# Grouped query attention: steps or batches walked innermost, eight banks for four chunks, projection weight split at another place

## What was changed

Four things are changed.

- The columns that a write of queries or outputs walks: `qbuf` is kept as batch, head, step where it was batch, step, head, and the innermost loop of the copies walks steps or batches where it walked batches or heads. The causal mask follows.
- Chunks 0 to 3 get banks 4 and 5, 6 and 7, 0 and 1, 2 and 3. The projection's first two tiles go to banks 6 and 7, then 0 and 1 as before, and the order of the calls on all three engines follows.
- `WprojHi` lies over the place of `WoutHi`, and the split of the projection weight is called earlier: on ScalarE ahead of the second batch of queries, on VectorE after the last tile's normalisation.
- The residual tiles `z3_all` are made in two parts of four, around `c_low` of the last tile.

```diff
--- before.py
+++ after.py
@@ -130,7 +130,7 @@
         lin = feat[:, 0:D]
         attnHi = over("attnHi", "scratch", 0, [REP, ROWS])
         attnLo = over("attnLo", "stream", 8192, [REP, ROWS])
-        WprojHi = over("WprojHi", "stream", 12288, [REP, D])
+        WprojHi = over("WprojHi", "WoutHi_place", 0, [REP, D])
         WprojLo = over("WprojLo", "late", 4096, [REP, D])
 
         hot_last = [over(f"hot_last{i}", "late", 4096 + i * ROWS, [ROWS]) for i in range(2)]
@@ -249,11 +249,16 @@
                 return self[k]
 
         s = Sems()
+        PROJ_BANK = (6, 7, 0, 1, 0, 1, 0, 1)
         LAST_BANK = (0, 1, 2, 3, 4, 6, 5, 7)
 
+        def out_bank(c, q):
+
+            return bank[(4, 6, 0, 2)[c] + q]
+
         def outputs_t(c, q):
 
-            return bank[4 + 2 * (c % 2) + q][:, :].rearrange("p (b s j) -> p b s j", b=8, j=REP)
+            return out_bank(c, q)[:, :].rearrange("p (b j s) -> p j s b", b=8, j=REP)
 
         def wait(eng, name, n):
 
@@ -286,7 +291,7 @@
 
         def attn_cols(attnT, c, q):
 
-            return attnT[:, :, :].rearrange("p j (s c i q) -> p c q i s j", s=S, c=CH, q=2)[:, c, q]
+            return attnT[:, :, :].rearrange("p j (s c i q) -> p c q j s i", s=S, c=CH, q=2)[:, c, q]
 
         def groups(t):
 
@@ -705,14 +710,12 @@
             def weighted(c):
                 if c == 0:
                     pe.wait_ge(s["d_ve"], CH)
-                if c >= 2:
-                    pe.wait_ge(s["d_lo"], 2 * (c - 1))
                 pe.wait_ge(s["d_te"], c + 1)
                 for m in range(CP // 2):
                     for o in range(2):
                         for q in range(2):
                             rows, out_rows = slice(GK * q, GK * q + GK), slice(GK * o, GK * o + GK)
-                            last = nc.tensor.matmul(bank[4 + 2 * (c % 2) + q][out_rows, m * P:(m + 1) * P],
+                            last = nc.tensor.matmul(out_bank(c, q)[out_rows, m * P:(m + 1) * P],
                                                     probT[rows, c, m, out_rows], Vrows[rows, c, 2 * m + o, :],
                                                     start=True, stop=True)
                 last.then_inc(s["d_pv"], 1)
@@ -724,10 +727,10 @@
                         pe.wait_ge(s["d_rows_even"], c - 1)
                     else:
                         pe.wait_ge(s["d_rows"], 2 * c + q + 1 if c < 2 else c + 3)
-                    transposes(bank[4 + 2 * (c % 2) + q], orows[c % 2][q]).then_inc(s["d_ot"], 1)
-
-            prob_t(0), prob_t(1), weighted(0), prob_t(2), weighted(1), prob_t(3), weighted_t(0), weighted_t(1)
-            weighted(2), weighted(3), weighted_t(2), weighted_t(3)
+                    transposes(out_bank(c, q), orows[c % 2][q]).then_inc(s["d_ot"], 1)
+
+            prob_t(0), prob_t(1), weighted(0), prob_t(2), weighted(1), prob_t(3), weighted_t(0), weighted(2)
+            weighted_t(1), weighted(3), weighted_t(2), weighted_t(3)
 
 
             pe.wait_ge(s["w_lo"], 5 * DK + 6 + REP)
@@ -762,11 +765,13 @@
                 if step < NT:
                     r = step
                     wait(pe, "e_h", r - 1)
+                    if r == 0:
+                        pe.wait_ge(s["d_lo"], 4)
                     for part, (rows, weights) in enumerate(((attnHi, WprojHi), (attnHi, WprojLo), (attnLo, WprojHi))):
                         if r == 0 and part == 2:
                             pe.wait_ge(s["d_lo"], 2 * CH)
                         for j in range(REP):
-                            last = nc.tensor.matmul(bank[r % 2][:, :], rows[:, j, r * P:(r + 1) * P], weights[:, j, :],
+                            last = nc.tensor.matmul(bank[PROJ_BANK[r]][:, :], rows[:, j, r * P:(r + 1) * P], weights[:, j, :],
                                                     start=(part == 0 and j == 0), stop=(part == 2 and j == REP - 1))
                     last.then_inc(s["e_p"], 1)
                 if step == NT:
@@ -952,9 +957,15 @@
             def cq(batch, j):
 
                 wait(act, "c_mm", 6 * batch + j + 1)
-                dst = qbuf[:, 0:4096].rearrange("p (b s j) -> p j s b", s=S, j=REP)[:, j, steps(batch), :]
-                src = (psA0, psA1)[j % 2][:, 0:(4 - batch) * P].rearrange("p (s b) -> p s b", b=B)
+                dst = qbuf[:, 0:4096].rearrange("p (b j s) -> p j b s", s=S, j=REP)[:, j, :, steps(batch)]
+                src = (psA0, psA1)[j % 2][:, 0:(4 - batch) * P].rearrange("p (s b) -> p b s", b=B)
                 nc.scalar.activation(dst, src, ACT.Copy).then_inc(s["c_qe"], 1)
+
+            def weights_late():
+                act.wait_ge(s["wlate_in"], 16)
+                act.wait_ge(s["b_w"], NT)
+                for j in range(REP):
+                    copy(WprojHi[:, j, :], WprojT[:, j, :], "w_hi")
 
             act.wait_ge(s["vecs_in"], 16)
             nc.scalar.activation(btmp[:, :], vec[:, V_BETA:V_BETA + 1], ACT.Identity, bias=vec[:, V_BETA + 1:V_BETA + 2]
@@ -1007,7 +1018,7 @@
             zt(1), b1(n), zt(2), zt(3), b2v(n), b2(n)
             act.wait_ge(s["a_o"], NT)
             cq(0, 0), zt(4), cq(0, 1), b3(n), zt(5), cq(0, 2), b5(n), cq(0, 3), zt(6)
-            cq(1, 0), cq(1, 1), zt(7), cq(1, 2), cq(1, 3)
+            weights_late(), cq(1, 0), cq(1, 1), zt(7), cq(1, 2), cq(1, 3)
 
 
             def values(c):
@@ -1028,21 +1039,16 @@
             def rows(c, halves):
                 act.wait_ge(s["d_pv"], c + 1)
                 for q in halves:
-                    copy(orows[c % 2][q], bank[4 + 2 * (c % 2) + q][:, :], "d_rows")
+                    copy(orows[c % 2][q], out_bank(c, q)[:, :], "d_rows")
 
             def outs(c):
                 for q in range(2):
                     act.wait_ge(s["d_ot"], 2 * c + q + 1)
                     nc.scalar.activation(attn_cols(attnHi, c, q), outputs_t(c, q), ACT.Copy).then_inc(s["d_hi"], 1)
 
-            def weights_late():
-                act.wait_ge(s["wlate_in"], 16)
-                for j in range(REP):
-                    copy(WprojHi[:, j, :], WprojT[:, j, :], "w_hi")
-
             values(1), values(0), exps(0), values(3), exps(1), values(2), prob_t(0), exps(2), prob_t(1), exps(3)
-            prob_t(2), rows(0, (0, 1)), weights_late(), prob_t(3), rows(1, (0, 1)), outs(0), outs(1)
-            rows(2, (1,)), rows(3, (1,)), outs(2), outs(3)
+            prob_t(2), rows(0, (0, 1)), prob_t(3), rows(1, (0, 1)), outs(0)
+            rows(2, (1,)), outs(1), rows(3, (1,)), outs(2), outs(3)
 
             for r in range(NT):
                 act.wait_ge(s["e_t"], r + 1)
@@ -1370,10 +1376,10 @@
                 for w in range(2):
                     last = spread_heads((keyB, valB)[w], kv_last[:, w, :], 2)
                 last.then_inc(s["d_keys"], 1)
-                dst = qbuf[:, 0:4096].rearrange("p (b s j) -> p j s b", s=S, j=REP)[:, :, steps(2), :]
+                dst = qbuf[:, 0:4096].rearrange("p (b j s) -> p j b s", s=S, j=REP)[:, :, :, steps(2)]
                 for i, ps in enumerate((psB0, psB1)):
                     dve.wait_ge(s["c_last"], 2 + i)
-                    pair = ps.rearrange("p (j h s b) -> p j h s b", j=2, h=2, b=B)
+                    pair = ps.rearrange("p (j h s b) -> p j h b s", j=2, h=2, b=B)
                     at = dst[:, 2 * i:2 * i + 2]
                     link(v.tensor_copy(at, pair[:, :, 0]))
                     last = v.tensor_tensor(at, pair[:, :, 1], at, ALU.add)
@@ -1449,12 +1455,19 @@
             weights_c(4, 6), b_state(n), c_low(4), c_z(6), b_div(n), c_low(5), b_lin_low(n), c_low(6)
             dve.wait_ge(s["a_o"], NT)
             ckv(0, 0), b_out(n), c_norm(n), ckv(0, 1), c_keep(n), c_z(n)
-            c_low(n)
-
-            for r in range(NT):
-                last = v.tensor_scalar(z3_all[:, r, :], x_all[:, r, :], kept[:, r, 0:1], kept[:, r, 1:2], ALU.subtract, ALU.mult)
-            last.then_inc(s["e_z3"], 1)
-
+            def weights_late():
+                for j in range(REP):
+                    dve.wait_ge(s["w_hi"], 5 * DK + 6 + j + 1)
+                    v.tensor_tensor(WprojLo[:, j, :], WprojT[:, j, :], WprojHi[:, j, :].bitcast(F32), ALU.subtract
+                                    ).then_inc(s["w_lo"], 1)
+
+            def residual(tiles):
+
+                for r in tiles:
+                    v.tensor_scalar(z3_all[:, r, :], x_all[:, r, :], kept[:, r, 0:1], kept[:, r, 1:2], ALU.subtract, ALU.mult
+                                    ).then_inc(s["e_z3"], 1)
+
+            weights_late(), residual(range(4)), c_low(n), residual(range(4, NT))
             ckv(1, 0), ckv(1, 1), last_heads()
 
             def scaled(c):
@@ -1473,7 +1486,7 @@
 
             def rows(c):
                 dve.wait_ge(s["d_pv"], c + 1)
-                v.tensor_copy(orows[c % 2][0], bank[4 + 2 * (c % 2)][:, :]).then_inc(s["d_rows_even"], 1)
+                v.tensor_copy(orows[c % 2][0], out_bank(c, 0)[:, :]).then_inc(s["d_rows_even"], 1)
 
             def outs(c):
                 for q in range(2):
@@ -1481,14 +1494,8 @@
```

(14 more changed lines are left out.)

## The program it belongs to

```python
ln1 = _layernorm(hidden_states, ln1_weight, ln1_bias)
qkv = jnp.einsum('sbh,oh->sbo', ln1, qkv_weight)
# 16 query heads of 32; 4 key and value heads, each shared by rep = 4 query heads
scores = jnp.einsum('qbhd,kbhd->bhqk', q, k) * scale
scores = jnp.where(causal, scores, -1e30)
attn = jax.nn.softmax(scores, axis=-1)
attn_out = jnp.einsum('bhqk,kbhd->qbhd', attn, v).reshape(S_, B_, H_)
proj_out = jnp.einsum('sbh,oh->sbo', attn_out, proj_weight)
hidden_after_attn = hidden_states + proj_out
ln2 = _layernorm(hidden_after_attn, ln2_weight, ln2_bias).reshape(-1, H_)
# then router, top 2 of 16 experts, two matmuls per expert
```

## Where the time went without the edit

| what | before |
| --- | --- |
| measured, median of 3 runs | 701.38 us |
| the profiled execution: its time | 701.39 us |
| the profiled execution: its span | 699.3 us |
| TensorE busy, whole span | 657.6 us (94%) |
| 306 to 327 us: TensorE busy, VectorE busy, ScalarE busy | 20.23, 15.25, 5.93 us of 21 |
| 327 to 337 us, scores and softmax: TensorE busy | 7.29 us of 10, granted clock 0.99 |
| 337 to 358 us, outputs: TensorE, VectorE, ScalarE busy | 13.45, 15.63, 14.94 us of 21, granted clock 0.76 |
| 358 to 386 us, projection and router | TensorE 27.27 us of 28, granted clock 1.00 |
| 411 us to the end, experts | TensorE 279.84 us of 289, granted clock 0.99 |

### Its profile

The page is one execution under the profiler, slowest core; times in us unless marked ns, Lnnn a source line. Parts: engine busy times, 40 slices in busy tenths (PEclk is TensorE's granted clock), DMA queues, the critical chain, the costliest instruction groups (busy, mean ns, idle before and its releaser), DMA issues.

```text
span 699.3 us, 11481 instructions
## 1 busy us (share of the span) xinstructions
PE 657.6 (94%) x4115; PEld 512.3 (73%) x4115; DVE 439.1 (63%) x1050; ACT 290.2 (41%) x686; POOL 102.2 (15%) x107
## 2 busy tenths in 40 slices
PE   6978999999999999999589888999999999999997
PEld 2725767585776757889468776888888888888885
DVE  0048755656565557758865754867767676767763
ACT  0243422212132236542733433555555555555550
POOL 0022010110201000000101460311111111111110
PEclk9999999999999999999889799999999999999999
DMA  8969945426062400133200796988888888888734
GB/s 295 427 234 388 283 188 202 144 111 231 23 255 66 189 1 1 61 120 123 120 1 1 248 289 152 391 308 293 291 293 288 286 292 284 286 287 282 261 80 179
DMA packets 34089, 144.38 MB, mean 206 GB/s; under 512 B 9749, under 2 KB 11669, under 8 KB 27277
## 3 DMA queue, kind: packets, MB, share of 16 engines
q1 hardware_dynamic: 28860, 132.97, 52.1%
q0 software_dynamic: 5200, 11.03, 7.2%
HBM read 123.16 MB, written 21.05 MB: 206 GB/s over the span
## 4 chain that ended last, share of the span: by engine, by line
PE 61%; issue 27%; DVE 6%; POOL 3%; ACT 2%; DMA 1%; POOLq 0%; DVEq 0%; SPq 0%
PE bank L800 20%; PE bank L819 5%; PE bank L809 4%; PE bank L821 4%; PE bank L820 4%; PE bank L419 3%; PE bank L769 2%; PE bank L428 2%; PE bank L757 1%; PE bank L606 1%; POOL x_all L1123 1%; PE bank L607 1%; PE bank L608 1%; POOL rstd L1105 1%; PE bank L530 1%
## 5 line engine op out<-in xcount | busy, mean ns | idle before, releaser
L800 PE MATMUL bank<-scratch,stream 128*128 128x160 f32 x1024 | 145.0, 303 | 3.9 <-DVE scratch L1606 2.3
L800 PEld LDWEIGHTS bank<-scratch,stream 128*128 128x128 f32 x1024 | 142.5, 192 | 6.7 <-DVE scratch L1606 2.6
L1636 DVE TENSOR_TENSOR w2lo<-stream,w2hi 128x512 fp32r<-128x512 f32 x128 | 87.9, 686 | 38.6 <-ACT w2hi L1061 38.6
L1061 ACT ACTIVATE w2hi<-stream 128x512 fp32r<-128x512 f32 x128 | 77.0, 614 | 0.0
L819 PE MATMUL bank<-w2hi,h1hi 128*128 128x512 f32 x128 | 52.0, 406 | 0.4 <-ACT scratch L1067 0.4
L1638 DVE TENSOR_TENSOR h1lo<-scratch,h1hi 128x128 fp32r<-128x128 f32 x128 | 37.4, 292 | 21.1 <-ACT h1hi L1069 21.0
L1172 POOL DMA_INDIRECT acc<-late,tokens x15 | 20.3, 1354 | 205.8 <-DVE late L1624 205.8
L821 PE MATMUL bank<-w2hi,h1lo 128*128 128x512 f32 x128 | 50.1, 391 | 0.0
L820 PE MATMUL bank<-w2lo,h1hi 128*128 128x512 f32 x128 | 49.8, 389 | 0.0
L874 ACT ACTIVATE stage<-bank 128x512 f32<-128x512 f32 x18 | 10.8, 598 | 86.6 <-PE bank L419 84.4
L1105 POOL TENSOR_TENSOR rstd<-ve,mhalf 128x1 f32<-128x1 f32 x24 | 13.2, 549 | 225.1 <-DVE ve L1195 225.1
(11 more groups left out here) (243 smaller groups left out, 1222.3 us busy)
## 6 DMA issues: line engine op xcount, KB each, us to landing
stream<-w SPq DMA_DIRECT2D x32, 2048.0 KB, 8.3
stream<-ctx_tr SPq DMA_DIRECT2D x8, 2048.0 KB, 7.7
stream<-ctx_nat SPq DMA_DIRECT2D x8, 2048.0 KB, 7.7
dispatched<-stageB SPq DMA_DIRECT2D x1, 5120.0 KB, 29.1
late<-dispatched SPq DMA_DIRECT2D x15, 256.0 KB
stream<-wqkv SPq DMA_DIRECT2D x1, 3072.0 KB, 22.9
stage<-phi SPq DMA_DIRECT2D x8, 256.0 KB, 7.5
acc<-x_all SPq DMA_DIRECT2D x1, 2048.0 KB, 7.2
```

Of the source, the lines that this page charges most:

```text
L800: last = nc.tensor.matmul(bank[2 + f % 2][:, 0:CAP], W1[q][:, k, f * P:(f + 1) * P], bufT[q][:, k, :], start=(k == 0), stop=(k == DK - 1))
L1061: nc.scalar.activation(w2hi[:, f, :], W2[q][:, f, :], ACT.Copy).then_inc(s["m_w2hi"], 1)
L1636: v.tensor_tensor(w2lo[:, f, :], W2[q][:, f, :], w2hi[:, f, :].bitcast(F32), ALU.subtract).then_inc(s["m_w2lo"], 1)
```

## Forecast, written ahead of the run

The prediction took the chain of waits between the last score inputs and the router, where TensorE is neither full nor fast, as the bound. Terms 1.7 + 4.0 + 1.5 + 0.4 = 7.6 us gave 693.8 us, range 690.8 to 697.2.

## Measured

New time over old: 0.9889, so faster.

The changed kernel took 695.63 us (median of 5 runs, 693.45 to 696.97), the kernel before 701.88 us in runs beside it (5 runs, 701.25 to 703.62). The ratio is 0.9889, 95% interval 0.9868 to 0.9911: 7.8 us (6.2 to 9.3) off 701.88 us. By the medians alone it is 6.25 us.

The account below looks back on a forecast made before the run.

Parts of the forecast that it names:

- the last queries: Two copies and two sums of the last queries, before the projection: expected to give 0.4 us.
- the term of the banks: Before the third weighted sum: banks 0 to 3 for chunks 2 and 3 remove 4.56 us of attnLo; counted 4.0 us.
- the term of the writes: Last four attnHi before the projection: 8-byte SBUF steps make each write 0.6 to 0.7 us, saving 1.5 of 3.73 us.
- The cost of a write: Attn evictions: excess of 1242 over 604 ns put on 4 KB write steps; 256-byte PSUM reads expected at 0.6 to 0.7 us.
- The way to a slower kernel that was named: Sixteen evictions with 256-byte PSUM reads at 2.3 us add about 10 us, ending near 704; slower by over 0.2%: 0.03.
- The split of the projection weight: Four weight casts leave the chain, so ScalarE evicts the last transposed chunk 1.7 us earlier; VectorE's 4.62 us hole absorbs subtractions.
- The clock: TensorE may hold its clock better through shorter gaps or lose it elsewhere: 3 us either way.

Follow-up runs that it names:

- the eight banks alone: Changed kernel with old walk and late split put back, keeping eight banks, call order, `WprojHi` place and two-part residual; 701.99 us, ratio 1.0002 to the kernel before.
- one kernel: Changed kernel with the sixteen attn writes stepping 256 bytes in SBUF and reading PSUM contiguously; 697.92 us (7 runs), ratio 0.9944 to the kernel before.

## Looking back

### Why the prediction was right in its sum and wrong in its terms

The main cause of the outcome: ScalarE and VectorE write the attention outputs in little more than half the time, because the neighbouring elements of a write now lie 8 bytes apart in SBUF and not 4 KB. VectorE's attnLo writes went from 1242 to 686 ns and ScalarE's attnHi writes from 1121 to 648 ns. They matter in the stretch from the start of the transposes of the last chunk's probabilities to the projection's first matmul. There such writes made up 9.23 us of the chain of waits before (0.94 + 4.56 + 3.73 of 16.11 us) and 3.01 us after (0.52 + 1.29 + 1.20 of 8.46 us). With only the new order of the loops of queries and outputs put on the kernel before, the stretch took 10.41 us, and about 1 us of that gain is a spell of low clock that came earlier; counted from the transposes of the values, 15.31 us further ahead in the kernel before, 4.67 us of the 7.65 were gained. The whole took 0.9945 of the time before (0.9924 to 0.9966), and with all parts 0.9889 (0.9868 to 0.9911), 695.63 us. With the old order of the loops alone put back in the changed kernel it was 0.9952 (0.9929 to 0.9976). So this part carries most of the gain in the stretch and about half of it in the whole.

- The sum. The forecast was 7.6 us off, 693.8 us, in a range of 690.8 to 697.2. The stretch that it argued about shrank by 7.65 us, where the terms for it add up to 7.2, and the last queries by 0.4 us (their copies took 0.61 us before and 0.42 after). The median came out at 695.63 us. That the sum stood is luck: the term of the banks and the term of the writes were each wrong by about 2 us or more, with opposite signs.
- The cost of a write, right. The prediction held the far step of the writes to be what costs, and reading PSUM with a step of 256 bytes to be free. Writing the same elements with a 256-byte step and reading PSUM in runs of 16 neighbours took 1234 ns on ScalarE and 1168 on VectorE; the way of the change took 648 and 686. The way to a slower kernel that was named, 2.3 us a write through slow PSUM reads, a price for which no row was given, is thereby excluded. The Trainium skill, page Advanced Engine Details and Errata, section SBUF Cachelines, states that SBUF has lines of 16 bytes and needs at least two hits on a line to absorb the access latency. The traces agree: single elements at 256 bytes or 4 KB take ScalarE 1.1 to 1.23 us for 512, and neighbours at 8 bytes, two to a line, 0.65 us. So do the last queries: single elements 256 bytes apart took 0.61 us for 256, and pairs of neighbours 256 bytes apart 0.42 us.
- The step that failed: the banks were given 4.0 us, as if the third weighted sum, that of chunk 2, waited for all of the 4.56 us of attnLo writes. In the kernel before it waited 2.66 us for the first two and started at 349.33 us; the last two stand in the chain ahead of the fourth weighted sum, that of chunk 3:

```profile
349.33 1.98 PE L715 MATMUL bank<-stage,wloop 64*64 64x128 f32 x32 [2.66 <-DVE attnLo L1481]
...
351.53 1.99 PE L715 MATMUL bank<-stage,wloop 64*64 64x128 f32 x32 [0.21 <-DVE attnLo L1481]
```

With the eight banks alone on the kernel before, the stretch shrank by 2.02 us; with the four shared banks put back in the changed kernel it grew by 0.89 us (1.86 counted from the value transposes, with 0.97 us of low clock in it). Lifting the wait lets TensorE start earlier, but VectorE still has to make those four writes and two row evictions, and they are the chain in its place (2.40 + 0.59 + 2.21 + 0.60 us with the banks alone).

- The short writes were given 1.5 us, for the last four attnHi alone. They are worth 4.67 us alone, counted from the value transposes, and 3.30 us on top of the rest: the four attnLo writes ahead of the fourth weighted sum shrink too (4.56 to 2.50 us in the chain).
- The split of the projection weight was given 1.7 us. Put back alone at its old place it lengthened the stretch by 1.93 us. The hole of 4.62 us on VectorE took the subtractions (2.49 us) and four residual tiles (1.91 us), and the way from the end of the second block to the value transposes grew no longer (29.17 us before, 28.80 after). The whole time doesn't show a gain: 0.9873 (0.9827 to 0.9920) with the split late, 0.9889 with it early, intervals that overlap.
- The clock was left at 3 us either way, and the shifts seen in the traces are of that size. Eight banks alone on the kernel before gained 2.02 us and took 701.99 us, ratio 1.0002 (0.9983 to 1.0022): in the traced execution the first twelve projection matmuls ran at half clock, 5.24 us instead of 3.12.

Open is why the time ahead of 300 us differs. The last `linThi`, the end of the second block, comes at 297.55 to 300.44 us in the eight profiled executions, without following any one part: 297.60 before, 300.34 after, 300.44 with the new loops alone, 297.55 with the banks alone, 298.10 with the split late. All of it is there at the first `linThi` already (85.7 to 88.6 us), ahead of anything that the change touches. The first 32 products of the weights took 15.57 to 15.76 us in the three early executions and 16.00 to 16.84 in the five late ones. It wasn't tested what sets that. So a difference of 2 us between two single executions says nothing on the parts. Nor do the whole times of the parts add up: the new loops with the eight banks and the late split took 0.9873 and the new loops alone 0.9945, where the way from the value transposes to the projection differs by only 1.05 us (25.70 and 26.75).

### What to carry to other kernels

Look at the mean of one instruction by shape: 1121 ns beside 604 on ScalarE for the same 512 elements names the step of the write as the first thing to change. A walk can be turned so that the far step falls on a PSUM read, which cost next to nothing here (648 ns beside 607 for a plain eviction), and the near one on SBUF. Before a wait for buffers is priced by the chain, ask whether the engine that frees the buffer must do the same work anyway; if it must, more buffers mostly reorder it: of a wait priced at 4.0 us they gave 2.02. Count also how many of the instructions joined in a piece of the chain the waiting one needs. And price TensorE's clock with every stretch of idle that is moved: in the traced execution 2 us won ahead of a dense stretch were lost again in its first twelve matmuls.

### What the runs showed of the hardware that was not expected

Pairs of neighbouring fp32 elements in SBUF, each pair 256 bytes from the next, are written as fast as a plain row: 0.42 us for 128x256 (L1384), as for the plain 128x256 copy to `kvb` (L1374), where single elements with that step took 0.61 (L1378 before). A short inner run of two was enough, a fully contiguous one was not needed.

Where the clock falls differs from one kernel to the next though most of their work is the same. It was 0.60 from 337 to 341 us and 0.50 from 349 to 353 us in the kernel before, low only between 337 and 345 us (0.81 and 0.76) in the changed one, 0.62 from 337 to 346 us in three of the others, and in three on the projection's first matmuls, where it cost 2.1 to 2.5 us. How much of this is the kernel and how much the single execution was not separated: one kernel took 697.70 to 697.92 us four times and 701.97 to 702.96 us three times.
